# Small vectors as rows, and one-time splits among the first taps, in the prologue of an adaLN, Mamba and mixture-of-experts kernel

**Profiler page.** The page is one execution under the profiler, slowest core; times in us unless marked ns, Lnnn a source line. Parts: engine busy times, 40 slices in busy tenths (PEclk is TensorE's granted clock), DMA queues, the critical chain, the costliest instruction groups (busy, mean ns, idle before and its releaser), DMA issues. The chain is left out here.

```text
span 2255.8 us, 48650 instructions
## 1 busy us (share of the span) xinstructions
PE 2163.8 (96%) x14808; PEld 1848.3 (82%) x14808; DVE 1834.9 (81%) x4196; ACT 1795.6 (80%) x4208; POOL 1595.6 (71%) x1810
## 2 busy tenths in 40 slices
PE   4679999999999999999999999999999999999997
PEld 3568888888888888888888888888888888888875
DVE  4678888888888888888888888888888888888873
ACT  2578878888888888888888888888888888888862
POOL 1446767777777777777777777777777777777675
PEclk9699999999999999999999999999999999999999
DMA  4221221222222122122122222222222222222210
GB/s 120 65 75 53 70 81 60 81 77 70 62 81 80 61 81 81 60 72 81 60 81 76 69 63 81 78 63 83 79 60 72 81 64 77 76 64 68 72 57 19
DMA packets 154257, 160.86 MB, mean 71 GB/s; under 512 B 17200, under 2 KB 136592, under 8 KB 154000
## 3 DMA queue, kind: packets, MB, share of 16 engines
q1 hardware_dynamic: 148848, 157.71, 22.6%
q10 hardware_dynamic: 5152, 0.04, 0.1%
HBM read 139.88 MB, written 17.83 MB: 70 GB/s over the span
## 5 line engine op out<-in xcount | busy, mean ns | idle before, releaser
L897 DVE SCALAR_TENSOR_TENSOR feat<-pa,cw,feat 128x512 f32<-128x512 f32 x567 | 423.4, 747 | 54.1 <-ACT feat L603 45.8
L1300 PE MATMUL pe<-e_hi,h_hi 128*128 128x512 f32 x1024 | 435.5, 425 | 5.6 <-ACT ex L746 2.6
L1300 PE MATMUL pe<-e_lo,h_hi 128*128 128x512 f32 x1024 | 405.6, 396 | 0.0
L1300 PE MATMUL pe<-e_hi,h_lo 128*128 128x512 f32 x1024 | 405.5, 396 | 0.0
L1300 PE MATMUL pa<-h_hi,w_hi 128*128 128x260 f32 x1260 | 377.2, 299 | 8.2 <-DVE feat L897 7.0
L1300 PE MATMUL pa<-h_hi,w_lo 128*128 128x260 f32 x1260 | 358.3, 284 | 0.0
L1300 PE MATMUL pa<-h_lo,w_hi 128*128 128x260 f32 x1260 | 357.9, 284 | 0.0
L675 ACT ACTIVATE lm<-lm,lndt 128x128 f32<-128x128 f32 x1024 | 326.4, 393 | 1.9
L665 ACT ACTIVATE lm<-lm,e3in 128x128 f32<-128x128 f32 x1024 | 325.2, 394 | 0.9 <-DMA lm<-cs_rows 0.9
L603 ACT ACTIVATE feat<-pa,cb,cw 128x512 f32<-128x512 f32 x189 | 146.9, 777 | 188.6 <-PE pa L1300 188.0
L439 POOL TENSOR_TENSOR rs<-ssq,neghalf 128x1 f32<-128x1 f32 x128 | 85.6, 669 | 274.7 <-DVE ssq L1004 274.7
(11 more groups left out here) (181 smaller groups left out, 5912.8 us busy)
## 6 DMA issues: line engine op xcount, KB each, us to landing
lm<-cs_rows SPq DMA_DIRECT2D x128, 512.0 KB, 3.9
ebc<-cs_rows SPq DMA_DIRECT2D x256, 128.0 KB, 3.5
xin<-_attn_hidden_states_dram SPq DMA_DIRECT2D x32, 512.0 KB, 3.7
xres<-_attn_hidden_states_dram SPq DMA_DIRECT2D x128, 128.0 KB, 3.1
out_dram<-x SPq DMA_DIRECT2D x128, 128.0 KB, 2.7
gz<-in_L_wmod_dram SPq DMA_DIRECT2D x2, 512.0 KB, 8.7
ex<-in_L_ffn_expert_w_dram SPq DMA_DIRECT2D x1, 1024.0 KB, 16.9
x<-in_L_ffn_expert_w_dram SPq DMA_DIRECT2D x1, 1024.0 KB, 18.6
```

What stands on the lines that cost most here:

```text
L897: dve.scalar_tensor_tensor(out=acc, in0=proj_bank(x, i)[:, :, 1 + j:1 + j + HT], scalar=cw[:, f, j:j + 1], in1=acc, op0=ALU.mult, op1=ALU. ...
L1300: return pe.matmul(o, lhsT=l, rhs=r, start=start, stop=stop, skip_group_check=True)
```

**Timings so far.**

| | us |
|---|---|
| median of 3 runs (2250.99 to 2261.37) | 2256.1 |
| profiled execution | 2257.78 |
| its span | 2255.8 |
| TensorE busy | 2163.8 (96%) |
| VectorE busy | 1834.9 (81%) |
| ScalarE busy | 1795.6 (80%) |
| GpSimd busy | 1595.6 (71%) |

**Reference program.**

```python
mod = (silu(c) @ wmod).reshape(8, 6, 1, 256)
sa, ca, ga, sb, cb, gb = (mod[:, i] for i in range(6))
ga, gb = ((2 * (g >= 0) - 1) * maximum(abs(g), 0.25) for g in (ga, gb))
h = layernorm(x) * (1 + ca) + sa
x = x + ga * mamba2(h)     # W_in, causal conv of 4 taps + SiLU, chunked scan, gated RMS norm, W_out
h = layernorm(x) * (1 + cb) + sb
x = x + gb * moe(h)        # softmax gate with bias, 8 experts, expert_w[e], expert_b[e], threshold 0.1
```

**Modification.** The condition is loaded as eight contiguous rows and transposed by TensorE, not loaded element by element. The experts' bias is loaded once as eight rows and spread over the partitions by a matmul with a selection matrix, not by twelve loads. The small vectors are split into three sets: taps (ScalarE's queue, after the SiLU), heads (the sync queue, behind the projection weights) and late ones (behind the output weights); each has its own wait. The SiLU's table is loaded ahead of its data. The splits of the output weights, expert weights, gate weights and bias, and the rows of the gates, move from behind the taps to places among them. The gates use bank 1 of `pd`, and their work rows lie in `h2f` and `eacc`, so that the loop's first use of `px`, `py` and `lm[0]` doesn't wait for them.

```diff
+        gsgn = h2f[0:NB].rearrange("p k n -> p (k n)")
+        gabs = eacc[0:NB, 2:4].rearrange("p a n -> p (a n)")
...
+        stage_b = pd[:, 1, 0:DM]
+        sel8 = ysq[0:NE, 0:P]
...
-        cond = [(cT[:, k], c_in[:, k * P:(k + 1) * P].rearrange("b p -> p b")) for k in range(KT)]
...
+        c_rows = eacc[0:NB, 3]
+        taps = [(cw[:], conv_w.rearrange("(f p) k -> p f k", p=P)), (cb[:], conv_b.rearrange("(f p) -> p f", p=P))]
+        heads = [(dst[:], src.rearrange("(o n) -> o n", o=1).to_broadcast([P, NH])) for dst, src in ((dtb_rep, dt_bias), (a_rep, a_log))]
+        n_vec = len(taps) + len(heads)
+        late = [(gb_rep[:], gate_b.rearrange("(o n) -> o n", o=1).to_broadcast([P, NE])), (nw[:], norm_w.rearrange("(f p) -> p f", p=P))]
...
-            sp.wait_ge(POOL0.sem, POOL0.at["bz"])
-            for r in bias_rows:
-                sp.dma_start(stage_b[r:r + NE], exp_b).then_inc(s_bias, 16)
+                if s_part is s_wo:
+                    for dst, src in late:
...
+                            sp.dma_start(dst, src).then_inc(s_late, 16)
+                if s_part is s_feat:
+                    for dst, src in heads:
+                        sp.dma_start(dst, src).then_inc(s_vec, 16)
...
                 if x.n >= 2:
                     sp.wait_ge(S["ydiag"], x.n - 1)
-                else:
-                    sp.wait_ge(DVE0.sem, DVE0.at[("grow", f"wolo{XT - 1}")[x.n]])
+                elif x.n == 1:
+                    sp.wait_ge(DVE0.sem, DVE0.at[f"wolo{XT - 1}"])
...
-            for dst, src in cond:
-                with nc.allow_non_contiguous_dma(reason="small vectors, once"):
-                    act.dma_start(dst, src).then_inc(s_c, 16)
-            for dst, src in vectors:
+            act.dma_start(c_rows, c_in).then_inc(s_cond, 16)
+            act.dma_start(b_rows, exp_b).then_inc(s_bias, 16)
+            nc.scalar.preload_act_table_set("silu_and_others")
+            act.wait_ge(PE0.sem, PE0.at["cT"])
+            act.activation(scT[:].rearrange("p k b -> p (k b)"), px[:, 0, 0:KT * NB], ACT.Silu).then_inc(ACT0.sem, 1)
+            for dst, src in taps:
                 with nc.allow_non_contiguous_dma(reason="small vectors, once"):
                     act.dma_start(dst, src).then_inc(s_vec, 16)
-            loaded(act, s_c)
-            act.activation(scT[:], cT[:], ACT.Silu).then_inc(ACT0.sem, 1)
             act.wait_ge(DVE0.sem, DVE0.at["m11"])
-            act.wait_ge(s_vec, 16 * len(vectors))
...
             do(n_h, act, 0)
             do(n_h, act, 2)
+            act.wait_ge(s_vec, 16 * n_vec)
             do(exp_u, act, 0)
...
             do(ln_dt, act, 0)
+            loaded(act, s_wo)
+            act.wait_ge(s_late, 16 * len(late))
+            for k in range(XT):
+                act.activation(wo_hi[:, k], stage_wo[:, k], ACT.Copy, scale=nw[:, k:k + 1]).then_inc(ACT0.sem, 1)
             do(ca2, act, 0)
             do(csT_rows, act, 0)
             do(decays, act, 0)
+            e_first(act, 0)
             do(ca3, act, 0)
+            e_first(act, 1)
             do(si0, act, 0)
             do(ca4, act, 0)
+            e_first(act, 2)
             do(si1, act, 0)
             do(ca5, act, 0)
-            e_first(act, 0)
+            e_first(act, 3)
             do(si2, act, 0)
-            e_first(act, 1)
             do(gzs, act, 0)
-            e_first(act, 2)
             do(gzs, act, 2)
...
-            act.activation(gates[:, 0].rearrange("p a n -> p (a n)"), py[:, 0], ACT.Copy).then_inc(ACT0.sem, 1)
+            act.activation(gates[:, 0].rearrange("p a n -> p (a n)"), pd[:, 1], ACT.Copy).then_inc(ACT0.sem, 1)
...
+            dve.wait_ge(POOL0.sem, POOL0.at["s1"])
+            dve.tensor_copy(sel8.rearrange("p (a e) -> p a e", e=NE), ident[0:NE, None, 0:NE].to_broadcast([NE, P // NE, NE])).then_inc(DVE0.sem, 1)
...
+            pe.wait_ge(s_cond, 16)
+            pe.wait_ge(POOL0.sem, POOL0.at["ident"])
+            for k in range(KT):
+                last = pe.transpose(px[:, 0, k * NB:(k + 1) * NB], c_rows[:, k * P:(k + 1) * P], ident[0:NB, 0:NB])
+            last.then_inc(PE0.sem, 1)
+            pe.wait_ge(s_bias, 16)
+            pe.wait_ge(DVE0.sem, DVE0.at["sel8"])
+            mm_(stage_b, sel8, b_rows, True, True).then_inc(PE0.sem, 1)
             loaded(pe, s_c)
             pe.wait_ge(ACT0.sem, ACT0.at["silu_c"])
...
             loaded(pe, s_mod)
+            pe.wait_ge(DVE0.sem, DVE0.at["blo"])
             for j, m in enumerate((2, 5)):
                 for k in range(KT):
-                    last = mm_(px[0:NB, 0, j * DM:(j + 1) * DM], scT[:, k], stage_m[k][:, m * DM:(m + 1) * DM], k == 0, k == KT - 1)
+                    last = mm_(pd[0:NB, 1, j * DM:(j + 1) * DM], scT[:, k], stage_m[k][:, m * DM:(m + 1) * DM], k == 0, k == KT - 1)
...
             pe.wait_ge(DVE0.sem, DVE0.at["grow"])
-            mm_(py[:, 0], ident[0:NB, 0:1].to_broadcast([NB, P]), grow, True, True).then_inc(PE0.sem, 1)
+            mm_(pd[:, 1], ident[0:NB, 0:1].to_broadcast([NB, P]), grow, True, True).then_inc(PE0.sem, 1)
```

More of the change, by code:

```diff
@@ L92, in adaln_mamba_moe @@
         d_fm = sb("d_fm", [P, XT])
-        cT = sb("cT", [P, KT, NB])
         scT = sb("scT", [P, KT, NB])
@@ L169, in adaln_mamba_moe @@
         s_wo = sem("s_wo")
+        s_cond = sem("s_cond")
         s_vec = sem("s_vec")
+        s_late = sem("s_late")
         s_exp = sem("s_exp")
@@ L194, in __init__ @@
                 self.at = {step: i + 1 for i, step in enumerate(steps)}
-        POOL0 = Steps("pool_0", ["z_ident", "ident", "neghalf", "eps", "zero", "o_tri", "tri", "s0", "s1", "bz"]
+        POOL0 = Steps("pool_0", ["z_ident", "ident", "neghalf", "eps", "zero", "o_tri", "tri", "s0", "s1"]
                       + [f"elo{i}" for i in range(4)])
[L198 to L203, removed]
+        ACT0 = Steps("act_0", ["silu_c", "expa"] + [f"wohi{k}" for k in range(XT)] + [f"ehi{i}" for i in range(4)] + ["g0"])
+        PE0 = Steps("pe_0", ["cT", "brows", "mod01", "grow", "mod23", "g0"])
+        DVE0 = Steps("dve_0", ["sel8", "wg0", "tmask", "is_lo"] + [f"m{j}{k}" for j in range(2) for k in range(KT)]
+                     + ["dhi", "dlo", "fhi", "flo", "zhi", "zlo", "a_rep", "bhi", "blo", "bsel", "bmix"] + [f"eb{t}" for t in range(T)]
+                     + [f"wolo{k}" for k in range(XT)] + ["ghi", "glo"]
+                     + [f"m{j}{k}" for j in range(2, 4) for k in range(KT)] + ["sgn", "abs", "max", "grow"])
         grow, cs_rows = rows[0:NB], slice(32, 32 + T * NH)
         csR = rows[cs_rows, 0:2 * P].rearrange("p (a n) -> p a n", a=2)
-        lm_flat = lm[:, 0].rearrange("p h n -> p (h n)")
-        gsgn, gabs = (lm_flat[0:NB, i * 2 * DM:(i + 1) * 2 * DM] for i in range(2))
+        gsgn = h2f[0:NB].rearrange("p k n -> p (k n)")
+        gabs = eacc[0:NB, 2:4].rearrange("p a n -> p (a n)")
         stage_w = feat[:, 1].rearrange("p f n -> p (f n)")[:, 0:KT * WC].rearrange("p (k n) -> p k n", k=KT)
@@ L213, in adaln_mamba_moe @@
         stage_wo = lm[:, 1].rearrange("p h n -> p (h n)").rearrange("p (k n) -> p k n", k=XT)
-        b_lo, b_mix, stage_b, b_hi = (eacc[:, i] for i in range(4))
+        b_lo, b_mix = eacc[:, 0], eacc[:, 1]
+        b_hi, b_rows = eacc[:, 3], eacc[0:NE, 2]
+        stage_b = pd[:, 1, 0:DM]
+        sel8 = ysq[0:NE, 0:P]
         tmask, is_lo = gsum, wsum[:, 0:1]
@@ L269, in adaln_mamba_moe @@
                                  exp_w[:, k * P:(k + 1) * P, :].rearrange("e p n -> p e n")))
-        cond = [(cT[:, k], c_in[:, k * P:(k + 1) * P].rearrange("b p -> p b")) for k in range(KT)]
-        vectors = [(cw[:], conv_w.rearrange("(f p) k -> p f k", p=P)), (cb[:], conv_b.rearrange("(f p) -> p f", p=P))]
-        for dst, src in ((dtb_rep, dt_bias), (a_rep, a_log), (gb_rep, gate_b)):
-            vectors.append((dst[:], src.rearrange("(o n) -> o n", o=1).to_broadcast([P, src.shape[0]])))
+        c_rows = eacc[0:NB, 3]
[3 more added lines that the diff above has]
+        late = [(gb_rep[:], gate_b.rearrange("(o n) -> o n", o=1).to_broadcast([P, NE])), (nw[:], norm_w.rearrange("(f p) -> p f", p=P))]
         d_halves = d_skip.rearrange("(o f two) -> o f two", o=1, two=2)
         for half in range(2):
-            vectors.append((d_fm[half * HD:(half + 1) * HD], d_halves[:, :, half].to_broadcast([HD, XT])))
-        vectors.append((nw[:], norm_w.rearrange("(f p) -> p f", p=P)))
-        bias_rows = [(t * 32 + part * NE) for t in range(T) for part in range(3)]
+            late.append((d_fm[half * HD:(half + 1) * HD], d_halves[:, :, half].to_broadcast([HD, XT])))
         def loaded(eng, s_part):
-            eng.wait_ge(s_part, 16 * (len(loads[s_part]) + (len(cond) if s_part is s_c else 0)))
+            eng.wait_ge(s_part, 16 * len(loads[s_part]))
         @block.sync
@@ L292, in _ @@
                         sp.dma_start(dst, src).then_inc(s_part, 16)
-            sp.wait_ge(POOL0.sem, POOL0.at["bz"])
-            for r in bias_rows:
```

(62 more changed lines are left out.)

**After the run.** Run time stayed within half a per cent, down by 0.44%.

| | us | runs |
|---|---|---|
| before, median | 2253.4 (2250.4 to 2262.8) | 13 |
| after, median | 2243.7 (2236.7 to 2254.8) | 13 |
| ratio after to before | 0.9956, 95% interval 0.9938 to 0.9973 | |

A ratio of 0.9956 on 2253.4 us is 9.9 us less, with an interval of 6 to 14 us. The profiled execution of after is one of the quickest: 2236.75 us, span 2234.9, clock 0.989. Two runs of after show how wide one program spreads: span 2234.9 at a mean granted clock of 0.989, and 2252.9 at 0.981. So the two profiles' spans, 20.9 us apart, are not the measure of the change; places in the prologue are compared instead.

What follows compares the result with a forecast made beforehand. The prediction took TensorE, busy 96% of the span, to bound the steady loop and waits to bound the prologue. Savings of 12, 3 and 1 us summed to 16 us: 2240 us, range 2230 to 2252.

Steps and rivals of the forecast that it cites:

- Removed waits: In the prologue: without waits for small loads, the first modulated activation comes near 13 us, 12 us less.
- the start near 8 us: In the prologue: the modulation matmuls, which started at 14.25 us, were estimated to start near 8.
- One-time work among the taps: VectorE's one-time work, 14.3 us between last taps and the loop's first statistics, goes among the taps: net 3 us gained.
- Among the taps: In the taps: VectorE has only about 5 us of idle time there, so they end some 6 us later.
- Behind the taps: Between the last taps and the loop's first masked product: the product comes about 9 us sooner after the taps.
- The clock: TensorE's granted clock, 0.53 in 100 to 110: a shorter pause may spare some of it, counted as 1 us.
- The strongest way against it: VectorE and GpSimd slow each other in expert-weight splits, taps stretch, clock stays low longer: 16 us lost, giving 2256.
- one for one: From prologue to end: what the prologue saves should reach the end in full, as the loop only starts sooner.

**Why the direction and the time were right, and one term of the sum had the wrong sign.**

**The forecast** was 16 us less, 2240 us: 12 us from removed waits for small loads, 3 us from one-time work moved off VectorE's list behind the convolution's taps to places among them, 1 us from TensorE's clock. Measured were 9.9 us less, 2243.7 us. That the time came within 4 us of 2240 is in part luck: the gain was 6 us short, but the forecast started from 2256.1 us, the median of three runs, where thirteen gave 2253.4.

**Main cause, shown.** The kernel became 9.9 us faster (ratio 0.9956, interval 0.9938 to 0.9973) because its prologue no longer waits for small loads: the first modulated activation comes at 12.4 us where it came at 25.1. With the front alone (condition as rows, early table, small vectors waited for in three sets, all one-time work left behind the taps) the kernel took 2238.6 us, ratio 0.9928 (0.9903 to 0.9952). With the new places alone (the loads and waits of before) it took 2256.1, ratio 0.9999 (0.9980 to 1.0018). The rest of the change gave part of the front's gain back: the first masked product (the product of `lm` and `gs`, in the loop's first step) comes at 63.9 us with the front alone and at 68.6 in the changed kernel. The two times differ that way too, but their intervals overlap.

**Removed waits, forecast 12 us: right.** The modulation was expected near 8 us and came at 7.78; the activation was expected near 13 and came at 12.42, 12.6 us sooner. Half of that is one wait: with ScalarE's wait for the small vectors moved behind the two modulated activations, and nothing else, the activation and the loop's first masked product both came 5.9 us sooner, and the time fell by 7.9 us (ratio 0.9965, 0.9946 to 0.9984). The other half is the SiLU, at 14 us before and 3.04 after; what the rows, the early table and the fewer loads ahead of it each give wasn't tested apart. (The forecast counts ten small loads behind the condition's two; there are eight.) That the start near 8 us was hit is luck: no row stood behind it, and it hangs on a detail that the forecast passed over. The matmul that spreads the bias stands ahead of the modulation in TensorE's list and waits for VectorE until 6.66. With the front alone, which lacks it, the modulation starts at 6.02, when its weights land, and the activation comes 14.4 us sooner than before.

**One-time work among the taps, forecast 3 us gained: wrong, it cost 3.** This is the step that failed. From the first modulated activation to the first masked product the kernel before takes 53.23 us, the front alone 53.28, the changed kernel 56.21. The two halves of the estimate, by the timelines:

- Among the taps: they were to end 6 us later, about 11 us of work less 5 us of VectorE's idle time. They ran for 28.7 us, first to last, where they ran for 18.6: 10.0 more. The inserted work took 10.3 us (1.25 + 1.57 + 1.67 + 1.64 + 4.16), and VectorE was idle there for 4.15 us after, 4.17 before. The idle time that was counted as room wasn't filled: a new wait of 2.13 us arose ahead of the fifth taps, for ScalarE, which waited for TensorE. Moving 1.57 us of the same work from ahead of the third taps to that very spot cut the wait to 0.62 and brought the product 1.4 us sooner.
- Behind the taps the product was to come 9 us sooner; it came 7.1 sooner (12.3 us after the last taps, 19.4 before). VectorE's list was emptied there, but ScalarE's chain of SiLU, gates, two passes over `lm` and a table load sets the product: VectorE waits 3.00 us for it. So VectorE's work behind the taps was partly free already. With the 4.16 us of the gates' rows put back there, the product came 3.7 us sooner than in the changed kernel, at 64.97, with VectorE still waiting 3.00 us, and the kernel took 2238.4 us (ratio 0.9923, 0.9896 to 0.9950). The other 6.1 us of moved work stayed among the taps in that kernel, and its stretch from activation to product, 52.53 us, is 0.7 us shorter than before, by one profile each. So with the gates' rows out of the taps the loss is gone.

**The clock, forecast 1 us gained: no gain to be seen, and by an estimate it can account for the loss above.** The granted clock was higher in part of the ramp (0.86 in 100 to 110, 0.53 before), but it fell to 0.54 in 40 to 50, among the taps, where it had been 1.00. In all four kernels with work moved among the taps it fell there, in none of the three without. The 46 matmuls that lead to the fifth taps took 9.4 us (37.42 to 46.81), where they took 5.8 (47.70 to 53.54), and VectorE's new wait of 2.13 us stands behind them. The clock fell once more at 56 us, and the 24 matmuls that ScalarE waits for behind the last taps took 4.4 us, where they took 3.0. An estimate from these rows: at the clock of the kernel before, up to 3.5 us (2.13 + 1.4) would be spared, as much as the loss of 3.0. No run changed the clock alone, so how the loss divides between the clock and the places of the work stays open. Why the clock fell stays open too: TensorE paused for 3.85 us ahead of it in the changed kernel and for 1.50 before, but with the pause cut to 2.28 the clock fell all the same, and in the kernel before it fell at 65 us, behind a pause of 1.30. In the ramp the low stretches lie elsewhere in each profile, and 13 runs of the same program spread over 18 us, at clocks of 0.981 to 0.989; the ratios above are therefore the measure, not two profiles' spans.

**The strongest way against it** was that splits on VectorE and GpSimd slow each other among the taps, that the clock stays low for longer, and that all the gain is lost. The slowing is there, a small part of it: the last operation of the gates' rows took 1.94 us beside GpSimd's split of expert weights, and 0.68 when put behind it; a cast of 16 columns took 1.43 us, and 0.17 in the kernel with the bias's work put ahead of it, where it came after GpSimd's split. GpSimd in the changed kernel:

```profile
40.39 4.86 POOL L502 TENSOR_TENSOR e_lo<-ex,e_hi 128x1024 fp32r<-128x1024 f32 x2 [20.78 <-ACT e_hi L764]
48.61 2.39 POOL L502 TENSOR_TENSOR e_lo<-x,e_hi 128x1024 fp32r<-128x1024 f32 x1 [3.37 <-ACT e_hi L764]
51.18 2.38 POOL L502 TENSOR_TENSOR e_lo<-x,e_hi 128x1024 fp32r<-128x1024 f32 x1 [0.18 <-ACT e_hi L764]
```

The cast, begun at 43.84, ends at 45.27, when the first two splits end (45.25). That is 2.5 us in all (1.26 + 1.26). The taps beside them kept their 2.32 us. It isn't new either: the kernel before paid more of it behind its taps, 6.4 us by the same measure, in these three operations of VectorE:

```profile
61.13 2.84 DVE L1165 SCALAR_TENSOR_TENSOR rows<-lm 8x512 f32<-8x512 f32 x1
63.90 2.31 DVE L1167 CAST g_hl<-gate_f 128x16 fp32r<-128x16 f32 x1
66.25 2.28 DVE L1169 TENSOR_TENSOR g_hl<-gate_f,g_hl 128x16 fp32r<-128x16 f32 x1
```

The Trainium skill, "SBUF — State Buffer", section "Who interferes with whom", says that a VectorE instruction with two SBUF inputs contends with a GpSimd instruction that reads SBUF; the trace agrees for the gates' rows, whose slowed operation reads two SBUF rows (1.94 us), and for the taps, which have one input in PSUM (2.32 us as elsewhere). The slowed cast has one input only, which that sentence doesn't cover.

**From the prologue to the end.** The forecast took what the prologue saves to reach the end one for one. The gain at the first masked product and the change of the time go together: 14.4 us sooner and 16 us less with the front alone, 9.7 and 9.9 in the changed kernel, 13.3 and 17 with the gates' rows put back, 5.9 and 7.9 with the one wait moved; 3.9 later and no change beyond some 4 us with the places alone. The intervals are 4 to 6 us to either side, so "one for one" is shown only within those.

**What to carry to other kernels.**

In a prologue, look first for waits that one engine has for loads it doesn't need yet: one semaphore for all small vectors held up the first activation by 6 us, and a moved line got that back. Before one-time work is moved off the stretch behind a stage, ask what ends last there: if another engine's chain does, work on an engine that waits for that chain is free where it is. Here 4.2 us of it were hidden behind the taps and cost 3.7 us among them, between operations that hand results around between three engines. Idle time spread in short waits over such a stage was no room by its sum: 10.3 us of work went in, and the 4.2 us of waits stayed as long. And look at TensorE's granted clock in the stage that the work moves into, too.

**What the runs showed of the hardware.**

- One program's time varied by 18 us in 13 runs, and the granted clock varied with it (0.989 at a span of 2234.9 us, 0.981 at 2252.9), so a gain of 10 us in 2250 needs more than one run of each.
- The granted clock fell to half among the first taps in every kernel that put more VectorE work there, even where TensorE's pause was 2.28 us; the kernel before had 1.50 there and kept 1.00, but fell at 65 us behind a pause of 1.30. So the length of the last pause alone doesn't tell.
- The same 46 matmuls took 5.8 us with the clock at 1.00 and 9.4 us where it fell to 0.50 on the way.
- A cast of 128 x 16 values on VectorE took 0.17 us by itself, and 1.43 and 2.31 us beside a GpSimd `tensor_tensor` over 1024 columns.
